# One causal mask of 64 rows for each pair of heads, in place of two of 32 rows

**Trace summary.** How to read it: one execution, slowest core, us unless ns; L and a number is a source line. 1 busy time by engine, 2 the same in 40 slices (tenths; PEclk the granted TensorE clock), 3 DMA queues, 4 the chain that set the end, 5 groups by cost and what they waited for, 6 DMA issues and landing times.

```text
span 488.2 us, 13142 instructions
## 1 busy us (share of the span) xinstructions
PE 409.9 (84%) x4094; PEld 238.0 (49%) x4094; DVE 350.4 (72%) x1113; ACT 337.7 (69%) x1174; POOL 195.2 (40%) x339
## 2 busy tenths in 40 slices
PE   5808899999899889988998899899988974888980
PEld 2504445455455544554554455455645541676860
DVE  5135857789798979897979788878988897362330
ACT  2204859888787879787878787887878694465730
POOL 5032334042623460545245434531161125167773
PEclk9965889999999999999999999999998996799995
DMA  6280112113121220223121311020111001377721
GB/s 205 44 289 13 45 21 70 44 44 88 26 64 48 81 59 28 59 70 87 43 47 39 87 43 43 3 83 0 43 49 40 1 2 44 104 229 222 226 92 34
DMA packets 43470, 34.90 MB, mean 71 GB/s; under 512 B 22022, under 2 KB 39567, under 8 KB 43440
## 3 DMA queue, kind: packets, MB, share of 16 engines
q1 hardware_dynamic: 39408, 25.41, 19.6%
q0 software_dynamic: 3456, 8.60, 4.9%
q10 hardware_dynamic: 576, 0.53, 0.3%
HBM read 17.00 MB, written 10.57 MB: 56 GB/s over the span
## 4 chain that ended last, share of the span: by engine, by line
issue 28%; PE 26%; DVE 24%; POOL 9%; ACT 7%; DMA 2%; SPq 2%; DVEq 0%; POOLq 0%; ACTq 0%
DVE neg_max L1334 15%; PE scores_ps L807 7%; PE misc_ps L703 5%; ACT probs L1087 5%; PE scores_ps L1025 3%; PE attn_ps L1025 3%; PE attn_ps L844 2%; POOL regions L570 2%; POOL v_scaled L586 2%; DVE z_inv L1343 2%; POOL out_x L640 2%; DVE v_rows L1223 1%; PE scores_ps L735 1%; PE misc_ps L660 1%; POOL x_ring L554 1%
## 5 line engine op out<-in xcount | busy, mean ns | idle before, releaser
L1087 ACT ACTIVATE probs<-scores_ps,neg_max 128x192 f32<-128x192 f32 (+7 forms) x512 | 251.8, 507 | 80.4 <-DVE neg_max L1334 76.8
L1334 DVE TENSOR_REDUCE neg_max<-scores_ps 128x1 f32<-128x192 f32 (+7 forms) x512 | 209.1, 448 | 49.2 <-PE scores_ps L823 46.6
L586 POOL TENSOR_TENSOR v_scaled<-v_rows,z_inv 128x128 f32<-128x128 f32 x128 | 49.5, 402 | 225.8 <-DVE z_inv L1343 225.3
L807 PE MATMUL scores_ps<-queriesT,keys 32*128 32x384 f32 (+7 forms) x1024 | 109.7, 453 | 12.7 <-ACT probs L1087 11.6
L1087 ACT ACTIVATION_READ_ACCUMULATOR probs<-scores_ps,neg_max 128x1 f32 x512 | 107.4, 210 | 0.0
L844 PE MATMUL attn_ps<-probs,v_scaled 128*32 128x512 f32 (+7 forms) x1024 | 81.7, 427 | 5.2 <-POOL v_scaled L586 5.2
L807 PEld LDWEIGHTS scores_ps<-queriesT,keys 32*128 32x128 f32 x1024 | 50.2, 187 | 57.4 <-ACT probs L1087 49.8
L640 POOL DMA_INDIRECT out_x<-probs x39 | 38.1, 976 | 13.6 <-issue 9.8
L703 PE MATMUL misc_ps<-xhatT,wq 128*128 128x512 f32 x56 | 29.2, 646 | 7.8 <-ACT stage L1070 7.4
L570 POOL DMA_INDIRECT regions<-x_rows,dest x32 | 31.5, 983 | 10.3 <-issue 10.3
L823 PEld LDWEIGHTS scores_ps<-causal_bf,mask_rows 32*128 32x128 bf16 x640 | 23.8, 94 | 24.0 <-issue 13.3
(11 more groups left out here) (174 smaller groups left out, 473.7 us busy)
## 6 DMA issues: line engine op xcount, KB each, us to landing
probs<-regions SPq DMA_DIRECT2D x39, 130.0 KB, 2.5
ctx_in<-in_ctx SPq DMA_DIRECT2D x8, 512.0 KB, 3.4
x_ring<-in_x SPq DMA_DIRECT2D x8, 512.0 KB, 4.3
keys<-stage SPq DMA_DIRECT2D x128, 32.0 KB, 2.1
queriesT<-stage SPq DMA_DIRECT2D x14, 256.0 KB, 2.4
expert_rows<-in_L_ffn_expert_w SPq DMA_DIRECT2D x1, 2048.0 KB, 11.4
out_x<-probs POOLq DMA_INDIRECT x39, 2.6
regions<-padding ACTq DMA_DIRECT2D x4, 130.0 KB
```

The source lines that it names most:

```text
L586: nc.gpsimd.tensor_tensor(v_scaled[:, slot].rearrange("p g (s d) -> p g s d", s=2), rows.rearrange("p a (g d) -> p (a g) d", d=HD).unsquee ...
L807: product = nc.tensor.matmul(score_columns(tiles[g] + m, queries(kb)), keys[h][rows, kb].rearrange("p s k -> p (s k)"), queriesT[h][rows, ...
L1087: nc.scalar.activation(probs[:, slot, g, 0:L], score_columns(n, L), ACT.Exp, bias=neg_max[:, slot, g:g + 1], accum_out=z_sum[:, slot, g:g ...
L1334: nc.vector.tensor_reduce(neg_max[:, blk % RING, g:g + 1], score_columns(n, queries(KEY_BLOCKS[blk % NKB])), AX_X, ALU.max, negate=True).t ...
```

**Starting point.**

| what | before |
|---|---|
| median of three runs, us | 488.03 (487.15 to 488.52) |
| the profiled execution's own time, us | 489.99 |
| its span in the profile, us | 488.2 |
| mean granted TensorE clock | 0.944 |
| TensorE matmul busy | 409.9 us (84%), 4094 matmuls |
| VectorE busy | 350.4 us (72%) |
| ScalarE busy | 337.7 us (69%) |
| GpSimd busy | 195.2 us (40%) |

**Reference program.**

```python
def attention(x, ctx):                       # per batch: x, ctx [512, 256]
    q, k, v = heads(ln(x) @ w_q + b_q), heads(ctx @ w_k + b_k), heads(ctx @ w_v + b_v)
    score = einsum("hqd,hkd->hqk", q, k) / sqrt(16)
    score = where(tril(ones((T, T))), score, -inf)
    attn = softmax(score, axis=-2)           # over q
    return merge(einsum("hqk,hkd->hqd", attn, v)) @ w_o + b_o

x = x + tanh(g_xattn) * attention(ln(x), ctx)
h = ln(x)
e = argmax(h @ gate_w.T)                     # one expert for each row
x = x + tanh(g_ffn) * (h + h @ expert_w[e].T)
```

**Modification.** Each pair's mask is one product with 64 rows of weights (one row for each key of a block) in place of two with 32. The rows 0 to 63 hold the weights and the mask for pairs 0 and 1, the rows 64 to 127 the same for pairs 2 and 3, and the products are issued in the order of pairs 0, 2, 1, 3. The two constant tiles are built with fewer instructions.

```diff
-        causal_bf = sb("causal_bf", [P, 2, KB], BF16)
-        mask_rows = sb("mask_rows", [P, 2, 2, KB], BF16)
+        causal_bf = sb("causal_bf", [P, KB], BF16)
+        mask_rows = sb("mask_rows", [P, 2, KB], BF16)
...
-                for c in range(2):
-                    for g, rows in enumerate(row_group):
-                        mask = causal_bf[rows, c, :]
-                        to = score_columns(tiles[g], KB)
-                        if len(kbs) == 2:
-                            apart = queries(kbs[0])
-                            to = score_columns(tiles[g], 2 * apart).rearrange(
-                                "p (a q) -> p a q", a=2)[:, :, 0:KB]
-                            mask = mask.unsqueeze(1).to_broadcast([32, 2, KB])
-                        masked = nc.tensor.matmul(to, mask_rows[rows, c, :, :].rearrange("p s k -> p (s k)"),
-                                                  mask, start=False, stop=(c == 1))
-                        if c == 1:
-                            masked.then_inc(scores_done[g], 1)
+
+                for g in (0, 2, 1, 3):
+                    rows = slice(KB * (g // 2), KB * (g // 2 + 1))
+                    mask = causal_bf[rows, :]
+                    to = score_columns(tiles[g], KB)
+                    if len(kbs) == 2:
+                        apart = queries(kbs[0])
+                        to = score_columns(tiles[g], 2 * apart).rearrange(
+                            "p (a q) -> p a q", a=2)[:, :, 0:KB]
+                        mask = mask.unsqueeze(1).to_broadcast([KB, 2, KB])
+                    nc.tensor.matmul(to, mask_rows[rows, :, :].rearrange("p s k -> p (s k)"), mask,
+                                     start=False, stop=True).then_inc(scores_done[g], 1)
...
-                for g in range(PAIRS):
-                    rows = slice(32 * g, 32 * (g + 1))
-                    for c in range(2):
-                        last = nc.vector.tensor_copy(mask_rows[rows, c, :, 32 * c:32 * (c + 1)],
-                                                     identity[rows, rows].unsqueeze(1)
-                                                     .to_broadcast([32, 2, 32]))
+                for half in range(2):
+                    rows = slice(KB * half, KB * (half + 1))
+                    last = nc.vector.tensor_copy(mask_rows[rows, :, :], identity[rows, rows].unsqueeze(1)
+                                                 .to_broadcast([KB, 2, KB]))
```

More of the change, by code:

```diff
@@ L485, in _ @@
             pool.wait_ge(consts_ready, 1)
-            for n, g in enumerate(reversed(range(PAIRS))):
-                for c in range(2):
[L488 to L492, removed]
+            for n, half in enumerate((1, 0)):
+                nc.gpsimd.affine_select(
+                    out=causal_bf[0:KB * (half + 1), :], in_=causal_bf[0:KB * (half + 1), :],
+                    compare_op=ALU.is_ge, fill=NEG, base=KB * half, pattern=[[1, KB]],
+                    channel_multiplier=-1).then_inc(consts_zeroed, 1)
                 pool.wait_ge(consts_zeroed, 2 + n)
@@ L509, in _ @@
             nc.gpsimd.memset(ones_bf[:], 1.0).then_inc(consts_zeroed, 1)
-            pool.wait_ge(consts_zeroed, 2 + PAIRS)
+            pool.wait_ge(consts_zeroed, 4)
             nc.gpsimd.iota(padding[:, ID:ID + 1].bitcast(U32), pattern=[[0, 1]], base=B * T,
```

**Estimate beforehand.** The prediction took the attention stage's TensorE-VectorE chain as the bound: 0.1 us earlier masks in 37 waits, 3.7 us, about two thirds kept, 2.5 us saved, giving 485.5 us, range 481.0 to 489.5 us.

**After the run.** Change in run time: +0.75%.

The changed kernel took 491.68 us (490.31 to 492.81, six runs) against 488.27 us (486.31 to 489.41, six runs) before: a ratio of 1.0075, with a 95% interval from 1.0047 to 1.0103. It is slower by about 3.4 us. A ratio here is taken over undisturbed runs alone, so it need not be the quotient of two medians.

A forecast was written before the change was run, and what follows sets the result against it.

The forecast's parts named there:

- Four products of 64 rows stream as long as eight of 32: Mask products on TensorE: four new ones run as two batches of two, streaming as many columns as the eight, 0.29 us.
- Every pair was finished in a second batch of products, so with one batch less the first pair is finished about 0.1 us earlier: Mask products in each round: pairs 0 and 2 finish in the first batch instead of the second, about 0.1 us earlier.
- The strongest way to the other side: First mask waits for two pairs' scores, halves do not overlap: 0.1 us more a round, about 492 us; slower 0.16.
- Only the rounds in which VectorE waits for a mask count, 37 of them, at 0.1 us each: VectorE's maxima: it waits for a mask in 37 of 512 reductions, saving 0.1 us each, 3.7 us.
- The order of the pairs: Mask products of a round: pair 1, second in VectorE's order, gains nothing.
- The setup saves nothing: Building the mask tiles in the setup: no time saved, as VectorE idles 1.71 us behind its mask copies.

**Why the prediction was wrong.**

The main cause is one more change of shape on TensorE in each round, from products with 32 rows of weights to products with 64. The masks that follow the scores start at least 0.11 us later for it and end about 0.10 us later, and this is what made the kernel slower by 3.4 us. It is shown by two kernels: adding to the old kernel one product of zeros with 64 rows ahead of the masks brought 499.79 us against 488.37 us, and adding two of 32 rows over the same rows brought 488.85 us.

- *Four products of 64 rows stream as long as eight of 32.* This was right: 0.23 us against 0.24 us for 64 columns, 0.28 us against 0.29 us for 128. Half as many instructions made the block no shorter.
- *Every pair was finished in a second batch of products, so with one batch less the first pair is finished about 0.1 us earlier.* This is the step that failed. It took for granted that the first product starts at the same moment as before. In the old trace four weight loads began 0.32 us ahead of the first mask product, under the last score products; this head start was read as a property of the order, and it belonged to the common shape. Among themselves the products of 64 rows have it too: in the round that starts at 209.22 us all four loads lie between 210.29 and 210.40 us, while products stream from 210.30 us, and the third load is for the rows on which the first product streams. But with 64 rows behind scores of 32 the first product came 1.07 us after the scores instead of 0.96 us, so VectorE's first search began 0.06 us later, not 0.1 us earlier. The gain that was forecast was there at half its size, since the search followed the first mask product by 0.24 us instead of 0.29 us; the late start outweighed it. With only half of the mask, as four products of 32 rows, the head start was there again, and the kernel took 486.34 us against 488.37 us, which is not clear of the noise.
- *The strongest way to the other side: products on two row groups wait for two pairs, and the two halves do not overlap, which makes 492 us.* The time was met, by about 0.1 us for a round, but from another cause, so the match is partly luck. The halves do overlap, as the block of four is no longer than the block of eight. What was lost lies ahead of the block, and the masks wait for the scores of all four pairs, not of two: where the last pair's scores came late, in the round that starts at 149.11 us, the first mask product came 1.44 us after the first score product, against 0.82 us in the same round of the old kernel.
- *Only the rounds in which VectorE waits for a mask count, 37 of them, at 0.1 us each.* The count was right; the sign was wrong. In the stretch of 70 rounds from 65.27 us before and 62.67 us after, 34 rounds have this wait. From the start of each to the start of the next they are 3.29 us longer together, about 0.10 us each. The other 36 are 0.13 us shorter together, though their masks end 0.07 to 0.11 us later as well. Two rounds in a row, the first with the wait and the second without it, and the start of a third; before, then after:

```profile
201.52 1.14 PE L807 MATMUL scores_ps<-queriesT,keys 32*128 32x512 f32 x8
...
204.82 0.44 PE L807 MATMUL scores_ps<-queriesT,keys 32*128 32x64 f32 x6
...
210.34 1.15 PE L807 MATMUL scores_ps<-queriesT,keys 32*128 32x128 f32 x16
```

```profile
200.31 1.14 PE L805 MATMUL scores_ps<-queriesT,keys 32*128 32x512 f32 x8
...
203.72 0.44 PE L805 MATMUL scores_ps<-queriesT,keys 32*128 32x64 f32 x6
...
209.22 1.15 PE L805 MATMUL scores_ps<-queriesT,keys 32*128 32x128 f32 x16
```

The first grows from 3.30 to 3.41 us, by what TensorE's next work is late in it (about 0.10 us) and not by the 0.06 us of VectorE's search. The second takes 5.52 and 5.50 us. In rounds without the wait the delay is taken up by a later wait that became shorter. TensorE's idle time (in brackets) ahead of two such places, before and then after:

```profile
170.55 0.18 PE L768 MATMUL misc_ps<-onehot,earlier_bf 128*128 128x32 bf16 x1 [0.36 <-issue]
...
212.09 0.33 PE L760 MATMUL misc_ps<-identity,logitsT 128*128 128x128 f32 x1 [0.48 <-DVE v_rows L1223]
```

```profile
169.04 0.18 PE L766 MATMUL misc_ps<-onehot,earlier_bf 128*128 128x32 bf16 x1 [0.24 <-issue]
...
210.97 0.33 PE L758 MATMUL misc_ps<-identity,logitsT 128*128 128x128 f32 x1 [0.38 <-DVE v_rows L1218]
```

These two places lost 0.12 and 0.10 us of waiting, about what the masks of the round had cost.

- *The order of the pairs.* It was seen that pair 1 gains nothing in the order 0, 2, 1, 3. In the order 0, 1, 2, 3 the changed kernel took 492.51 us, no better, so the order is not the cause.
- *The setup saves nothing.* This was right: VectorE idled 2.67 us ahead of its next copy instead of 1.71 us, and the first score product began at 23.00 us instead of 22.95 us.

The Trainium skill, in TensorEngine Tiling (Array Packing), section Key Properties, says "Mode switching requires drain: Changing tiling mode (not just tile) drains the TensorE". The trace agrees: with 64 rows the first load comes at 201.38 us, 0.07 us ahead of the modelled end of the score products (201.45 us), while loads of 32 rows stood 0.43 us ahead of their products. In the kernel with a product of zeros of 64 rows, all eight loads of 32 rows come at 207.66 us, 0.08 us ahead of that product's modelled end (207.74 us). The first product of 64 rows is 0.11 us later for it here.

**What to carry to other kernels.**

Before fewer, larger products replace small ones, look at the shape of the products just ahead of them: if the weight loads in the timeline stand well ahead of their products, that head start can be lost with the shape. Price it by adding one empty product of the new shape to the old kernel, with an empty product of the old shape as control. Count that price in the rounds in which the next engine waits for these products; in the others a later wait can take it up. And compare the time between two like places of a long steady stretch, since the spans of two single executions can agree by chance.

**What the runs showed of the hardware that had not been expected.**

Products of one shape on other row groups can start ahead of one that comes late, but it did not help. In one round of the kernel before, six mask products stand ahead of the last score product in the timeline:

```profile
150.80 1.29 PE L807 MATMUL scores_ps<-queriesT,keys 32*128 32x256 f32 x7
151.62 0.23 PE L823 MATMUL scores_ps<-causal_bf,mask_rows 32*128 32x64 bf16 x6
151.93 0.37 PE L807 MATMUL scores_ps<-queriesT,keys 32*128 32x256 f32 x1
152.15 0.22 PE L823 MATMUL scores_ps<-causal_bf,mask_rows 32*128 32x64 bf16 x2
```

VectorE's search for the first pair still began only at 152.41 us, after the last two masks of 152.15 us, though six had begun at 151.62 us. That products report in the order of the program would explain it, but this is not shown. In the same round of the changed kernel no mask starts ahead:

```profile
149.11 1.51 PE L805 MATMUL scores_ps<-queriesT,keys 32*128 32x256 f32 x8
150.55 0.23 PE L822 MATMUL scores_ps<-causal_bf,mask_rows 64*128 64x64 bf16 x4
```

Its first mask product comes 1.44 us after the first score product, against 0.82 us before, but the round's next work only 0.11 us later than before, 1.60 us after the first score product against 1.49 us.

The granted clock of the first batch differs between executions. The four products of one projection behind the first five rounds took 3.78 us in the profile of before (at 61.56 us) and 3.15 us in that of after (at 59.59 us); in later batches it took 1.98 us in both, at a granted clock of 1.00. The granted clock was 0.50, the lower level of 1.2 GHz, from 59 to 65 us in the profile of before, and from 58.6 to 61.8 us in that of after, and 1.00 (2.4 GHz) after that, from 65.3 and from 62 us to 80 us. So the projection ran wholly at the lower level before, and in part after. Ahead of it, from 49 to 58 us, the granted clock had been 1.00 in both, and from 51 to 58.5 us TensorE had idled three times for ScalarE, for 0.41 to 1.26 us. The stretch from the first scores to the start of the 70 rounds took 42.32 us before, 39.67 us after, and 40.46 to 42.99 us in the experiments. Such a difference is as large as the effect under study.
